# Row sums of the softmax: summed probabilities as weights against 64 columns of ones, in place of ones as weights, a copy and four transposes

## The chip, the cores and the metric

One core of a Trainium2 chip. The time is the device time of one execution in microseconds, as the median of the runs; a profiled execution is one more run, with a trace. TensorE multiplies, ScalarE, VectorE and GpSimd work element by element, SyncE issues the DMAs.

## The reference

The input x is 2 x 2048 x 256, f32. Two sublayers, each with a layer norm ahead and a residual added behind. The first is a tanh recurrence over 2048 tokens. The second is an attention with 8 heads of 64, whose values and outputs are mixed from 5 expert projections, 2 chosen a head and token:

```python
q = (x @ Wq).reshape(b, t, h, dh).transpose(0, 2, 1, 3)
k = (x @ Wk).reshape(b, t, h, dh).transpose(0, 2, 1, 3)
v = jnp.einsum('bthe,btek->bhtk', wv, xv)          # wv: top 2 of 5, sigmoid
scores = jnp.einsum('bhid,bhjd->bhij', q * scale, k)
probs = jax.nn.softmax(scores, axis=-1)
attn = jnp.einsum('bhij,bhjd->bihd', probs, v)
out = jnp.einsum('bthe,bthk,ekd->btd', mask_o, attn, Wo)
```

The change is in the softmax's denominators: the sum over the keys j of the exponentials, one number for each query i and head.

## The kernel before

The recurrence is done first, with the sequence cut in 64 pieces that run side by side, on 128x128 weights (lines 907 to 936). The attention follows, all f32. Its work is cut in 32 units: 2 batches x 4 pairs of heads x 4 chunks of 512 queries (NU = 32). A unit has 16 steps, one for each 128 keys, and the steps g and g + 1 make a block (BLOCK = 2), so a unit has 8 blocks, told apart by j = 0, 2, ... 14. Keys stand on the partitions, queries run along the row, and the two heads of a pair have a half each (h = 0 "low", h = 1 "high").

The order on each engine is written out by hand, block by block:

- TensorE (loop at line 1028): a score maximum for a later unit (`maximum`, L797), the scores of both steps (`scores`, L818, added onto what ScalarE put in PSUM), a second maximum, then what stands in BESIDE for this block, further maxima in the first units, then the products with the values for the two steps of the block before (`product`, L830). Work beside waits until the block's first exponential is done (`first_read`).
- ScalarE (line 1224): the exponentials of both steps (L1089), the copy of the query shift into the PSUM banks of the next block's first step (`seed`, L1117), the copies that belong to the work beside, and the seed of the next block's second step. The work beside uses the banks which that second seed overwrites, so this seed waits until they have been read (lines 1094 to 1110).
- VectorE (line 742): the maxima's reductions (L602) and the running sum of the low head's probabilities (`add_low`, L630, into sum_lo at the end of the unit). GpSimd does the same for the high head (`add_high`, L562, into sum_hi), mixes values and mixes outputs.
- SyncE issues all DMAs, in an order by step.

At the end of a unit sum_lo and sum_hi (128 x 512, a partial sum for each partition and query) still have to be summed over the partitions, and the result has to stand with the queries on the partitions, since the outputs are turned that way and then scaled. Before the change that takes, in the next unit:

- block j = 4, `sum_up` (L838): two matmuls with a 128x64 matrix of ones as weights and 512 moving columns, one for each half of the bank's partitions; each row of the result holds the sums. ScalarE copies the bank to sums_t (`keep_sums`, L1129).
- block j = 6, `turn_sums`: four 128x128 transposes of sums_t by TensorE (L844), into the "columns" bank; right behind them `turn_rows`, four transposes of the outputs o_t (also L844), which ScalarE copies to o_rows (L1141).
- block j = 8, `inverse` on VectorE: the reciprocal of 8 numbers a partition, read from the columns bank (L636), multiplied into the output gates (`chosen`, L643), which GpSimd's output mix waits for (L536).

The last unit's sums are made behind the loop (lines 1060 to 1069), with the last output rows. Each f32 matmul runs as two passes, each with its own weight load; a transpose is one pass.

Of the kernel before, what the change touches and what calls it, by code (L numbers as in the profile page):

```python
# [9 lines left out]
ACT = mybir.ActivationFunctionType  # L10
AX = mybir.AxisListType

P = 128
# [28 lines left out]
CH = 512  # L42
# [71 lines left out]
for _g in range(0, STEPS, BLOCK):  # L114
    _u, _j = divmod(_g, UNIT)
    _what = []
    if projection_in(_g):
        _what.append(("projection", PROJECTIONS[projection_in(_g)]))
    if _u and _j == 4:
        _what.append(("sums", _u - 1))  # L120
    if projected_in(_g):
        _what.append(("projected", projected_in(_g)[0]))
    if _u and _j == 6:
        _what += [("columns", _u - 1), ("rows", _u - 1)]
    if _u + 1 < BY_TENSOR and _j == (12 if _u else 14):
        _what += [("shift", _u + 1)] * 2
    _what += [("turned", f) for f in turned_in(_g)]
    BESIDE[_g] = _what
# [18 lines left out]
def layer(nc, x, wi_t, wh_t, bi, bh, wq, wk, w_tok, wo, out):  # L147
# [5 lines left out]
    with ExitStack() as ctx:  # L153
# [59 lines left out]
        o_rows = sb("o_rows", [P, 4, 2, DH])  # L213

        probs = [sb(f"probs{n}", [P, 2, CH]) for n in range(PBUF)]
        sum_lo, sums_t = sb("sum_lo", [P, CH]), sb("sums_t", [P, CH])
        sum_hi = [sb(f"sum_hi{n}", [P, CH]) for n in range(2)]

        mixed_v = sb("mixed_v", [P, 2, 2, E, DH])
        mixed_o = sb("mixed_o", [P, 2, 2, E, DH])  # L220
# [38 lines left out]
        shift_ready, shift_turned, shift_copied, seed_in = sems("shift_ready", "shift_turned", "shift_copied", "seed_in")  # L259
        shift_out, shift_in = sems("shift_out", "shift_in")  # L260
        s_full, exp_done, av_step, o_out = sems("s_full", "exp_done", "av_step", "o_out")
        lo_added, hi_added, summed_up, sums_kept, sums_turned = sems("lo_added", "hi_added", "summed_up", "sums_kept", "sums_turned")
        inv_known, inv_ready, o_turned, o_ready = sems("inv_known", "inv_ready", "o_turned", "o_ready")
        ident_copied = sem("ident_copied")
        xv_in, v_link, v_ready = sems("xv_in0", "xv_in1", "xv_in2"), sem("v_link"), sem("v_ready")
# [41 lines left out]
            return s_ps[2 + PROJECTIONS[key] % 2] if key in FIRST else beside("projection", PROJECTIONS[key])  # L307

        def sums_bank(u):
            return beside("sums", u) if u < NU - 1 else s_ps[0]  # L310

        def columns_bank(u):
            return beside("columns", u) if u < NU - 1 else s_ps[1]

        def rows_bank(u):
            return beside("rows", u) if u < NU - 1 else s_ps[0]
# [28 lines left out]
        with nc.Block() as block:  # L345
# [250 lines left out]
            def _(eng):  # L596
# [35 lines left out]
                def inverse(u):  # L632
                    p, c = divmod(u, NCH)
                    b, hp = divmod(p, PAIRS)
                    eng.wait_ge(sums_turned, u + 1)
                    v.reciprocal(inv[:], columns_bank(u)[:].rearrange("p (i h n) -> p i h n", i=4, h=2)[:, :, :, 0]  # L636
                                 ).then_inc(inv_known, 1)
                    eng.wait_ge(inv_known, u + 1)
                    if u:
                        eng.wait_ge(o_mixed, 2 * u)  # L640
                    else:
                        eng.wait_ge(gates_ready, JT // 4)
                    v.tensor_tensor(chosen[:], gates[:, B + b, 4 * c:4 * c + 4, 2 * hp:2 * hp + 2, :],  # L643
                                    inv[:].unsqueeze(3).to_broadcast([P, 4, 2, E]), ALU.mult).then_inc(inv_ready, 1)
# [97 lines left out]
                for g in range(0, STEPS + BLOCK, BLOCK):  # L742
                    u, j = divmod(g, UNIT)
                    for f in projected_in(g - BLOCK) if g else ():
                        finish(f)
                    if j == 8 and u:
                        inverse(u - 1)
                    ahead = maxima_in(g) if g < STEPS else ()
                    for m in ahead[0:1]:
                        maximum(m)  # L750
                    for step in range(max(g - BLOCK, 0), g):
                        add_low(step)
                    for m in ahead[1:]:
                        maximum(m)
                    if g == 4:
                        sigmoids(12)
                    elif g == 8:
                        choose(12)
# [5 lines left out]
            def _(pe):  # L764
# [69 lines left out]
                def sum_up(u):  # L834
                    pe.wait_ge(lo_added, (UNIT - 1) * (u + 1))
                    pe.wait_ge(hi_added, (UNIT - 1) * (u + 1))
                    for h, of in enumerate((sum_lo, sum_hi[u % 2])):
                        ins = mm(sums_bank(u)[HALVES[h], :], ones[:], of[:], start=True, stop=True)  # L838
                    ins.then_inc(summed_up, 1)

                def turn(bank, x):
# [2 lines left out]
                        ins = mm(bank[:, i * P:(i + 1) * P], x[:, i * P:(i + 1) * P], ident[:], start=(i == 0), stop=True,  # L844
                                 is_transpose=True, skip_group_check=True)
                    return ins

                def turn_sums(u):
                    pe.wait_ge(sums_kept, u + 1)
                    turn(columns_bank(u), sums_t).then_inc(sums_turned, 1)  # L850

                def turn_rows(u):
                    pe.wait_ge(o_out, u + 1)
# [174 lines left out]
                for g in range(0, STEPS, BLOCK):  # L1028
                    ahead = maxima_in(g)
                    for m in ahead[0:1]:  # L1030
                        maximum(m)
                    for step in (g, g + 1):
                        scores(step)
                    for m in ahead[1:2]:
                        maximum(m)
                    for n, (what, of) in enumerate(dict.fromkeys(BESIDE[g])):
                        first_read(g, 1 if what == "shift" else n)
                        if what == "projection":
                            project(list(PROJECTIONS)[of])
                        elif what == "sums":  # L1040
                            sum_up(of)
                        elif what == "columns":
                            turn_sums(of)
                        elif what == "rows":
                            turn_rows(of)
                        elif what == "turned":
                            turn_acc(of)
                        elif what == "shift":
                            spread_shift(of, shift_banks(of)).then_inc(shift_turned, 1)
                        elif what == "projected":  # L1050
                            for f in (of, of + 1):
                                project_rows(f)
                    for m in ahead[2:]:
                        maximum(m)
                    if g:
                        product(g - 2)
                        product(g - 1)
# [2 lines left out]
                sum_up(NU - 1)  # L1060
                for f in range(IN_TAIL, IN_TAIL + 2):
                    turn_acc(f)
                turn_sums(NU - 1)
                turn_rows(NU - 1)
                for f in range(IN_TAIL, IN_TAIL + 2):
                    project_rows(f)
# [5 lines left out]
            def _(act):  # L1072
# [18 lines left out]
                def seed(g):  # L1091

                    u = g // UNIT
                    if g % BLOCK:
                        act.wait_ge(exp_done, 2 * g - 4)
                        for what, of in BESIDE[g - 1 - BLOCK]:
                            if what == "projection":
                                act.wait_ge(kept, of + 1)
                            elif what == "sums":
                                act.wait_ge(sums_kept, of + 1)  # L1100
                            elif what == "columns":
                                act.wait_ge(inv_known, of + 1)
                            elif what == "rows":
                                act.wait_ge(o_ready, of + 1)
                            elif what == "shift":
                                act.wait_ge(shift_copied, of + 1)
                            elif what == "turned":
                                act.wait_ge(turned_out, of + 1)
                            elif what == "projected":
                                act.wait_ge(y_ready, of + 2)  # L1110
                    else:
                        act.wait_ge(exp_done, 2 * g)
                    if u < BY_TENSOR:
                        act.wait_ge(shift_copied, u + 1)
                    else:
                        act.wait_ge(shift_in, 16 * (u - BY_TENSOR + 1))
                    a(s_pair[pair_of(g)][:], shift_t[u % 2][:].bitcast(F32), ACT.Copy).then_inc(seed_in, 1)  # L1117

                def shift_over(u):
# [1 line left out]
                    if u >= 2:  # L1121
                        act.wait_ge(seed_in, seeds(UNIT * (u - 1) - 1))
                    a(shift_t[u % 2][:], shift_banks(u)[:], ACT.Copy).then_inc(shift_copied, 1)

                def keep_sums(u):
                    act.wait_ge(summed_up, u + 1)
                    if u:
                        act.wait_ge(sums_turned, u)
                    a(sums_t[:], sums_bank(u)[:], ACT.Copy).then_inc(sums_kept, 1)  # L1129

                def outputs_over(u):
                    act.wait_ge(av_step, UNIT * (u + 1))
# [91 lines left out]
                for g in range(0, STEPS, BLOCK):  # L1224
# [9 lines left out]
                    for what, of in dict.fromkeys(BESIDE[g]):  # L1234
                        if what == "projection":
                            keep(list(PROJECTIONS)[of])
                        elif what == "sums":
                            keep_sums(of)
                        elif what == "rows":
                            rows_over(of)  # L1240
                        elif what == "turned":
# [1 line left out]
                    if g + BLOCK + 1 < STEPS:  # L1243
                        seed(g + BLOCK + 1)
                outputs_over(NU - 1)
                keep_sums(NU - 1)
                for f in range(IN_TAIL, IN_TAIL + 2):
                    turned_over(f)
                rows_over(NU - 1)
# [33 lines left out]
```

## Time and profile before

| | us |
|---|---|
| median of 3 runs | 1607.07 (1605.76 to 1608.0) |
| profiled execution | 1606.4 |
| its span | 1604.6 |

The span runs from the first to the last instruction; the execution has 1.8 us around it. Engines in the profile: PE is TensorE's matmuls, PEld its weight loads (they overlap with PE), DVE is VectorE, ACT ScalarE, POOL GpSimd, SP SyncE. In a line of the timeline, "x8" says that eight like instructions are merged, the first number is the start of the first and the second how long the merged piece lasts; the square brackets have the engine's idle time before and who ended it. A matmul's recorded duration includes its way through the array, so starts, not durations, tell how fast they follow each other. All passes carry the line of the Python call that made them.

### The profile page before, as it was taken

To read this page: it belongs to the slowest core of one execution; us is meant where nothing else is said; L and a number is where in the kernel's file an instruction comes from. 1 tells how busy PE (TensorE), PEld (TensorE's weight loads), DVE (VectorE), ACT (ScalarE), POOL (GpSimd) and SP (SyncE) were. 2 spreads that over 40 slices of the span, in tenths; PEclk is the share of its full clock that TensorE was granted. 3 is DMA by queue.
4 is the path that set the end of the run, shared out by engine and by line. 5 is a ranking of instruction groups with operands and counts; after the bars stand their busy time and mean duration, and the time that the engine had idled before them with its cause. 6 is when DMAs were issued, how large, how long until landed. Compare 5 with 4: busy or idle time off the path is not lost.

```text
span 1604.6 us, 23741 instructions
## 1 busy us (share of the span) xinstructions
PE 1525.5 (95%) x7633; PEld 642.9 (40%) x7633; DVE 1044.2 (65%) x1377; ACT 1230.7 (77%) x1551; POOL 1314.0 (82%) x1200
## 2 busy tenths in 40 slices
PE   6989969999999999999999999999999999999997
PEld 5985433333333333333333333333333333333333
DVE  7106447777777777777777776676666677787632
ACT  3324627788888888888888888888888888898883
POOL 1006665989999999999999998888888889998766
PEclk9997979999999999999999999999999999999999
DMA  3005320101111111111111121110211111100112
GB/s 135 0 1 128 106 91 1 40 9 31 30 37 30 31 30 37 30 31 30 37 47 47 47 68 52 52 51 21 81 51 28 37 33 30 31 14 14 34 40 60
DMA packets 79686, 68.39 MB, mean 43 GB/s; under 512 B 34832, under 2 KB 74832, under 8 KB 79056
## 3 DMA queue, kind: packets, MB, share of 16 engines
q1 hardware_dynamic: 79568, 66.94, 14.8%
q8 instruction: 59, 0.97, 0.3%
q14 instruction: 59, 0.48, 0.1%
HBM read 50.55 MB, written 16.37 MB: 42 GB/s over the span
## 4 chain that ended last, share of the span: by engine, by line
PE 79%; ACT 10%; issue 4%; DVE 3%; POOL 3%; DMA 1%; ACTq 0%; SPq 0%; POOLq 0%; DVEq 0%
PE av L830 28%; PE s_ps L818 19%; PE mx_ps L797 9%; ACT probs L1089 9%; PE s_ps L781 7%; PE s_ps L911 3%; PE s_ps L922 3%; PE s_ps L884 2%; PE s_ps L838 2%; PE s_ps L844 2%; PE s_ps L989 2%; DVE tops L602 1%; PE s_ps L870 1%; POOL rank L482 1%; PE mx_ps L884 1%
## 5 line engine op out<-in xcount | busy, mean ns | idle before, releaser
L602 DVE TENSOR_REDUCE tops<-mx_ps 128x2 f32<-128x1024 f32 x512 | 625.1, 1221 | 334.3 <-PE mx_ps L797 331.3
L562 POOL TENSOR_TENSOR sum_hi<-sum_hi,probs 128x512 f32<-128x512 f32 x448 | 572.1, 1277 | 99.1 <-ACT probs L1089 86.4
L1089 ACT ACTIVATE probs<-s_ps 128x1024 f32<-128x1024 f32 x512 | 497.2, 1022 | 154.5 <-PE s_ps L818 94.7
L1117 ACT ACTIVATE s_ps<-shift_t 128x1024 f32<-128x1024 f32 x510 | 515.2, 1024 | 44.9 <-DVE y L651 21.0
L830 PE MATMUL av<-probs,v_sb 128*64 128x512 f32 x2048 | 492.1, 601 | 0.3 <-POOL v_sb L522 0.3
L818 PE MATMUL s_ps<-q_s,k_s 64*128 64x512 f32 x2048 | 490.6, 597 | 1.3 <-ACT s_ps L1117 1.3
L797 PE MATMUL mx_ps<-k_hi,q_hi 64*128 64x512 f32 x1024 | 294.7, 572 | 24.6 <-DVE tops L602 23.6
L630 DVE TENSOR_TENSOR sum_ps<-probs,sum_ps 128x512 f32<-128x512 f32 x416 | 287.2, 690 | 35.5 <-ACT probs L1089 16.1
L818 PEld LDWEIGHTS s_ps<-q_s,k_s 64*128 64x128 f32 x2048 | 180.6, 186 | 157.1 <-ACT s_ps L1117 111.3
L797 PEld LDWEIGHTS mx_ps<-k_hi,q_hi 64*128 64x128 f32 x1024 | 95.9, 184 | 343.8 <-DVE tops L602 233.6
L830 PEld LDWEIGHTS av<-probs,v_sb 128*64 128x64 f32 x2048 | 132.7, 136 | 250.3 <-issue 235.5
L506 POOL TENSOR_TENSOR mixed_v<-xv_c,gates 128x640 f32<-128x640 f32 x128 | 158.6, 1261 | 32.5 <-DMA xv_c<-xv_dram 20.7
L536 POOL TENSOR_TENSOR mixed_o<-o_rows,chosen 128x640 f32<-128x640 f32 x128 | 158.4, 1259 | 8.9 <-ACT o_rows L1141 4.0
L290 POOL TENSOR_TENSOR sm<-st 128x8 f32<-128x8 f32 (+1 forms) x5 | 1.0, 207 | 119.4 <-DVE st L729 118.8
L513 POOL TENSOR_TENSOR mixed_v<-mixed_v 128x512 f32<-128x512 f32 x64 | 82.1, 1283 | 0.5
L547 POOL TENSOR_TENSOR acc<-acc,mixed_o 128x640 f32<-128x640 f32 x48 | 74.3, 1547 | 0.2
L1164 ACT ACTIVATE h_t<-s_ps,bias 128x128 f32 (+1 forms) x96 | 30.1, 364 | 57.6 <-PE s_ps L922 56.6
L542 POOL TENSOR_TENSOR acc<-acc,mixed_o 128x640 f32<-128x640 f32 x48 | 74.1, 1543 | 0.2
L781 PE MATMUL s_ps<-xn_t,w_odd 128*64 128x512 f32 x256 | 62.0, 605 | 2.8
L781 PE MATMUL s_ps<-xn_t,w_even 128*64 128x512 f32 x256 | 62.0, 609 | 2.2
L519 POOL TENSOR_TENSOR v_sb<-mixed_v 128x256 f32<-128x256 f32 x64 | 51.2, 800 | 4.5 <-issue 0.4
L989 PE MATMUL s_ps<-w_tok_sb,xn_t 128*128 128x400 f32 x128 | 52.4, 536 | 0.0
(120 smaller groups left out, 1143.0 us busy)
## 6 DMA issues: line engine op xcount, KB each, us to landing
xv_c<-xv_dram SPq DMA_DIRECT2D x64, 320.0 KB, 3.1
shift_t<-shift_dram SPq DMA_DIRECT2D x29, 512.0 KB, 5.1
xv_dram<-tok_sb SPq DMA_DIRECT2D x32, 160.0 KB, 1.8
x_sb<-x SPq DMA_DIRECT2D x4, 1024.0 KB, 7.5
x_dram<-x_sb SPq DMA_DIRECT2D x8, 512.0 KB, 5.7
x<-x_dram SPq DMA_DIRECT2D x32, 128.0 KB, 2.3
out<-y SPq DMA_DIRECT2D x64, 64.0 KB, 2.1
acc_dram<-acc SPq DMA_DIRECT2D x4, 640.0 KB, 3.5
```

The lines of the kernel that those rows point to most:

```text
L506: linked(e.tensor_tensor(mixed_v[:, j], xv_c[t % 3][:, j].unsqueeze(1).to_broadcast([P, 2, E, DH]), gates[:, p // PAIRS, 2 * n + j, p % PA ...
L536: linked(e.tensor_tensor(mixed_o[:, j], o_rows[:, 2 * batch + j].unsqueeze(2).to_broadcast([P, 2, E, DH]), chosen[:, 2 * batch + j].unsque ...
L562: e.tensor_tensor(a, a0, x, ALU.add).then_inc(hi_added, 1)
L602: v.tensor_reduce(tops[:, u % 2, i, c, :], mx_ps[:], AX.X, ALU.max).then_inc(mx_free, 1)
L630: v.tensor_tensor(to[:], x, former, ALU.add).then_inc(lo_added, 1)
L781: ins = mm(bank_of(key)[half, :], w_pair[p % 2][:, k, 0 if what == "k" else 1, half], tokens[:, k, :], start=(k == 0), stop=(k == DC - 1))
L797: ins = mm(mx_ps[:, h, :], q_hi[u % SLOTS][HALVES[h], i * P:(i + 1) * P], k_hi[p % 2][HALVES[h], c * CH:(c + 1) * CH], start=True, stop=True)
L818: mm(s_ps[2 * pair_of(g) + h], k_s[p % 2][HALVES[h], j * P:(j + 1) * P], q_s[u % SLOTS][HALVES[h], :], start=False, stop=True, skip_group_ ...
L830: ins = mm(av[HALVES[h], :], v_sb[p % 2][:, j, h, :], probs[g % PBUF][:, h, :], start=(j == 0), stop=(j == UNIT - 1))
L989: last = mm(s_ps[t % B][:, 0:XV + GL], x2_t[:, k, t % B, t // B * P:(t // B + 1) * P], w_tok_sb[:, k, :], start=(k == 0), stop=(k == DC - 1))
L1089: a(probs[g % PBUF][:], s_pair[pair_of(g)][:], ACT.Exp, scale=SCALE).then_inc(exp_done, 2)
L1117: a(s_pair[pair_of(g)][:], shift_t[u % 2][:].bitcast(F32), ACT.Copy).then_inc(seed_in, 1)
```

## The change

`sum_up` now makes eight matmuls. The weights are 128x128 pieces of sum_lo and sum_hi, the moving operand is the 128x64 matrix of ones; output piece (i, h) is 128 queries by 64 equal columns and lands in columns (2i + h) x 64 of the bank, where the transposes had put it before. The copy to sums_t and the four transposes go, with their semaphores and the columns bank. VectorE's `inverse` reads the sums bank itself, a block earlier (j = 6), and the seed that overwrites this bank waits for it. In the block j = 6 only `turn_rows` is left, in the first bank instead of the second. A buffer of the same size keeps sums_t's place in SBUF (`unused_xn`).

```diff
     if _u and _j == 6:
-        _what += [("columns", _u - 1), ("rows", _u - 1)]
+        _what.append(("rows", _u - 1))
...
         def sums_bank(u):
-            return beside("sums", u) if u < NU - 1 else s_ps[0]
-
-        def columns_bank(u):
-            return beside("columns", u) if u < NU - 1 else s_ps[1]
+            return beside("sums", u) if u < NU - 1 else s_ps[1]
...
                 def inverse(u):
-                    eng.wait_ge(sums_turned, u + 1)
-                    v.reciprocal(inv[:], columns_bank(u)[:].rearrange("p (i h n) -> p i h n", i=4, h=2)[:, :, :, 0]
+                    eng.wait_ge(summed_up, u + 1)
+                    v.reciprocal(inv[:], sums_bank(u)[:].rearrange("p (i h n) -> p i h n", i=4, h=2)[:, :, :, 0]
...
-                    if j == 8 and u:
+                    if j == 6 and u:
                         inverse(u - 1)
...
                     for h, of in enumerate((sum_lo, sum_hi[u % 2])):
-                        ins = mm(sums_bank(u)[HALVES[h], :], ones[:], of[:], start=True, stop=True)
+                        for i in range(4):
+                            ins = mm(sums_bank(u)[:, (2 * i + h) * DH:(2 * i + h + 1) * DH], of[:, i * P:(i + 1) * P], ones[:],
+                                     start=(h == 0 and i == 0), stop=True, skip_group_check=True)
                     ins.then_inc(summed_up, 1)
...
-                def turn_sums(u):
-                    pe.wait_ge(sums_kept, u + 1)
-                    turn(columns_bank(u), sums_t).then_inc(sums_turned, 1)
...
                             elif what == "sums":
-                                act.wait_ge(sums_kept, of + 1)
-                            elif what == "columns":
                                 act.wait_ge(inv_known, of + 1)
...
-                def keep_sums(u):
-                    act.wait_ge(summed_up, u + 1)
-                    if u:
-                        act.wait_ge(sums_turned, u)
-                    a(sums_t[:], sums_bank(u)[:], ACT.Copy).then_inc(sums_kept, 1)
```

The calls of `turn_sums` and `keep_sums` in the loops and behind them go too.

## Rows read from the trace of the kernel before

**Rows 1.** The page: busy time (share, instructions), and the chain that ended last, by engine.
```profile
PE 1525.5 (95%) x7633; PEld 642.9 (40%) x7633; DVE 1044.2 (65%) x1377; ACT 1230.7 (77%) x1551; POOL 1314.0 (82%) x1200
...
PE 79%; ACT 10%; issue 4%; DVE 3%; POOL 3%; DMA 1%; ACTq 0%; SPq 0%; POOLq 0%; DVEq 0%
```

**Rows 2.** Windows: three blocks and a unit; length, busy by engine, clock, DMA share, GB/s.
```profile
831.52:836.82 5.30, 5.19 (x28) 1.82 (x25) 3.65 (x4) 4.30 (x6) 5.30 (x5) 1.00 0.13 46
836.82:842.27 5.45, 5.33 (x30) 2.40 (x28) 4.15 (x7) 4.59 (x6) 5.31 (x6) 1.00 0.04 0
842.27:846.62 4.35, 4.32 (x22) 1.58 (x20) 3.65 (x4) 3.58 (x5) 4.35 (x5) 1.00 0.06 1
819.24:859.68 40.44, 40.00 (x191) 14.45 (x190) 29.10 (x34) 35.36 (x40) 40.02 (x34) 1.00 0.16 47
```

**Rows 3.** Timeline of TensorE's matmuls, 830 to 847 us: start, length, line.
```profile
833.75 0.64 PE L838 MATMUL s_ps<-sum_lo,ones 128*64 128x512 f32 x1
...
834.66 1.89 PE L830 MATMUL av<-probs,v_sb 128*64 128x512 f32 x8
...
839.04 0.66 PE L844 MATMUL s_ps<-ident,sums_t 128*128 128x128 f32 x4
839.53 0.60 PE L844 MATMUL s_ps<-ident,o_t 128*128 128x128 f32 x4
840.06 1.94 PE L830 MATMUL av<-probs,v_sb 128*64 128x512 f32 x8
```

**Rows 4.** Timeline of ScalarE and of VectorE in the same stretch.
```profile
835.61 0.58 ACT L1129 ACTIVATE sums_t<-s_ps 128x512 f32<-128x512 f32 x1
836.27 1.03 ACT L1117 ACTIVATE s_ps<-shift_t 128x1024 f32<-128x1024 f32 x1
837.96 1.94 ACT L1089 ACTIVATE probs<-s_ps 128x1024 f32<-128x1024 f32 x2 [0.66 <-PE s_ps L818]
...
841.64 1.03 ACT L1117 ACTIVATE s_ps<-shift_t 128x1024 f32<-128x1024 f32 x1 [0.17 <-ACT o_rows L1141]
...
834.26 1.22 DVE L602 TENSOR_REDUCE tops<-mx_ps 128x2 f32<-128x1024 f32 x1
...
840.99 0.20 DVE L636 RECIPROCAL inv<-s_ps 128x8 f32<-128x8 f32 x1
```

**Rows 5.** Lines 838 and 844 alone: duration in ns, shortest, median, longest.
```profile
L838 PE MATMUL s_ps<-sum_lo,ones x64: 592/592/645, 303.0 to 1579.9; 128*64 128x512 f32 x64
...
L844 PE MATMUL s_ps<-ident,sums_t x128: 272/273/332, 309.7 to 1581.6; 128*128 128x128 f32 x128
```

**Rows 6.** Timeline of the recurrence, 60 to 63 us: matmuls, then weight loads.
```profile
59.76 1.06 PE L911 MATMUL s_ps<-xn_t,wi_sb 128*128 x8
60.65 1.06 PE L922 MATMUL s_ps<-h_t,wh_sb 128*128 x8
61.55 1.06 PE L911 MATMUL s_ps<-xn_t,wi_sb 128*128 x8
...
60.55 0.97 PEld L922 LDWEIGHTS s_ps<-h_t,wh_sb 128*128 128x128 f32 x8
```

**Rows 7.** Line 922 alone, as rows 5: a matmul of the recurrence.
```profile
L922 PE MATMUL s_ps<-h_t,wh_sb x376: 275/275/372, 20.2 to 113.2; 128*128 x176, 128*128 128x128 f32 x12
```

**Rows 8.** Timeline of TensorE's weight loads, 830 to 847 us.
```profile
839.04 0.43 PEld L844 LDWEIGHTS s_ps<-ident,sums_t 128*128 128x128 f32 x4 [0.55 <-ACT probs L1089]
```

**Rows 9.** Timeline of TensorE, 302 to 308 us: the first sums.
```profile
303.00 0.64 PE L838 MATMUL s_ps<-sum_lo,ones 128*64 128x512 f32 x1
...
304.79 0.51 PE L797 MATMUL mx_ps<-k_hi,q_hi 64*128 64x512 f32 x2 [0.71 <-DVE tops L602]
```

**Rows 10.** Timeline of TensorE, 1578 to 1583 us: the last sums.
```profile
1579.49 0.59 PE L838 MATMUL s_ps<-sum_lo,ones 128*64 128x512 f32 x1
...
1581.22 0.66 PE L844 MATMUL s_ps<-ident,sums_t 128*128 128x128 f32 x4
...
1582.24 1.08 PE L884 MATMUL mx_ps<-wo_sb,acc_t 128*64 128x256 f32 x8
```

More of the change, by code:

```diff
@@ L215, in layer @@
         probs = [sb(f"probs{n}", [P, 2, CH]) for n in range(PBUF)]
-        sum_lo, sums_t = sb("sum_lo", [P, CH]), sb("sums_t", [P, CH])
+        sum_lo = sb("sum_lo", [P, CH])
         sum_hi = [sb(f"sum_hi{n}", [P, CH]) for n in range(2)]
+        sb("unused_xn", [P, CH])
         mixed_v = sb("mixed_v", [P, 2, 2, E, DH])
@@ L261, in layer @@
         s_full, exp_done, av_step, o_out = sems("s_full", "exp_done", "av_step", "o_out")
-        lo_added, hi_added, summed_up, sums_kept, sums_turned = sems("lo_added", "hi_added", "summed_up", "sums_kept", "sums_turned")
+        lo_added, hi_added, summed_up = sems("lo_added", "hi_added", "summed_up")
         inv_known, inv_ready, o_turned, o_ready = sems("inv_known", "inv_ready", "o_turned", "o_ready")
@@ L1041, in _ @@
                             sum_up(of)
-                        elif what == "columns":
-                            turn_sums(of)
                         elif what == "rows":
@@ L1062, in _ @@
                     turn_acc(f)
-                turn_sums(NU - 1)
                 turn_rows(NU - 1)
@@ L1099, in seed @@
                             elif what == "sums":
-                                act.wait_ge(sums_kept, of + 1)
-                            elif what == "columns":
                                 act.wait_ge(inv_known, of + 1)
@@ L1236, in _ @@
                             keep(list(PROJECTIONS)[of])
-                        elif what == "sums":
-                            keep_sums(of)
                         elif what == "rows":
@@ L1245, in _ @@
                 outputs_over(NU - 1)
-                keep_sums(NU - 1)
                 for f in range(IN_TAIL, IN_TAIL + 2):
```

## The prediction

> **What bounds the kernel now.** I read first the shares of the page and the chain that ended last, then the attention stage in windows, then single instructions. TensorE is busy 95% of the span and carries 79% of the chain; ScalarE has 10% of it [rows 1]. So a microsecond on TensorE counts in most places, one on ScalarE only where TensorE waits for it.
>
> The attention stage is 32 units (one 512-query chunk of a head pair each) of eight blocks. The windows are cut where a block's first score matmul starts [rows 2]: the block with the sums lasts 5.30 us, the next one, with the two groups of transposes, 5.45, a block with nothing beside its work 4.35, a whole unit 40.43. The granted clock is 1.00, the upper level (2.4 GHz), in all of them. TensorE is busy 5.19 of 5.30 and 5.33 of 5.45, so what is taken from or given to it there is seen. ScalarE is busy 4.30 and 4.59 in the same blocks, and it sat idle 0.66 us ahead of its exponentials at 837.96 [rows 2, 4]: its copy of the sums, 0.58 us, lies beside TensorE's products.
>
> **What is taken away.** Per unit (the count 64 of the ones matmuls for each half, two passes a unit, gives 32 units [rows 5]):
>
> 1. The two matmuls with ones as weights. Each f32 matmul is two passes; the two halves of the columns run at the same time. From their start at 833.75 to the first product at 834.66 TensorE gives them 0.91 us [rows 3].
> 2. Four transposes of sums_t. They start at 839.04, those of o_t at 839.53: 0.49. The first of the eight is 332-273 = 0.06 longer (its weights are loaded in the open) [rows 5], and this falls on o_t once sums_t is gone. TensorE saves 0.43.
> 3. ScalarE's copy, 0.58 [rows 4]. It goes from under TensorE's products, so I count nothing for it.
>
> **What is added.** Eight f32 matmuls, 128x128 weights (the sums), 64 columns of ones moving: 16 passes, each with its own load of 128 weight columns. The stream of 64 columns is short; the load is not. No row shows a full-width load with so short a stream, so I bound it. The nearest row is the recurrence, f32 with 128x128 weights and 128 moving columns: groups of eight passes start at 59.76, 60.65 and 61.55, 0.894 us apart, 0.112 a pass, and eight loads run in 0.97 us beside them [rows 6]. The four transposes of o_t, with 128 columns moving as well, start 0.11 apart (0.60-0.27 = 0.33 for three steps [rows 3, 5]), so stream and load both come to about that, and halving the stream leaves the load. From below: the transposes' own loads, four in 0.43 with 0.14 for each, do not hold them up [rows 8]; were a sum's load as cheap, the pass would take half of 0.11, 0.056. From above: load and stream one behind the other, 0.11+0.056 = 0.167. I take 0.112, since same type, same weights, same width.
>
> 16 x 0.112 = 1.79. The first load lies open because the pass waits for the exponential: 372-275 = 0.10 in the recurrence's worst pass [rows 7]. The change from full-width weights back to the 64-column products costs too: the four of o_t hold TensorE 840.06-839.53 = 0.53, which is 0.09 more than 4 x 0.11, and the products' first load then lies open, 645-592 = 0.05 [rows 3, 5]. With 0.05 off for the last pass's shorter stream: 1.79+0.10+0.09+0.05-0.05 = 1.98. The ones matmuls ended in the same tiling as the products and paid none of this. **Sum block: 1.98-0.91 = +1.07.**
>
> **Who is late next.** In the transposes' block TensorE would need 5.45-0.43 = 5.02. ScalarE: its last copy of the shift (the seed) in that block ends at 841.64+1.03 = 842.67, 5.85 us after the block's first score matmul at 836.82; the second step's scores start some 0.05 behind a seed and 0.86 behind the first step's (two passes of 0.43; the products, passes of 512 columns too, take 1.89-0.59 = 1.30 for three [rows 3, 5]), so ScalarE's round is 5.85+0.05-0.86 = 5.04 [rows 2, 4]. The block comes to 5.04. **Transposes' block: -0.41.** If that gain did not come at all it would be 0; if all, -0.43.
>
> **The moved wait.** The bank of the sums is now free only when VectorE has read it (inv_known), one reciprocal. ScalarE waits for that ahead of the second seed of the sum block, and everything of ScalarE's next block is queued behind. VectorE is in the reduction that starts at 834.26 until 835.48. The sums would end at about 833.75+0.10+16x0.112+0.16 = 835.80, the reciprocal (0.20 [rows 4]) at 836.05, the seed would run 836.1 to 837.1. Before, it was to start at 836.27 [rows 4], behind the copy. It is needed by the second step's scores of the next block, 836.82+1.07+0.86 = 838.75: 1.6 us of cover, so nothing. The wait on inv_known at the later block goes, the inverse being done a block earlier; before, VectorE was through with it at 841.19 and the seed behind it started at 841.64, for o_rows [rows 4]. No DMA is issued from the moved step; SyncE's and GpSimd's queues keep their order. GpSimd is busy 40.02 of 40.44 in a unit [rows 2], but a longer unit gives it room.
>
> **Sum.** A regular unit: +1.07-0.41 = +0.66. The sums of 31 units are done inside the loop. In the first of these a further score maximum stands behind the sums and waits for VectorE: ones matmuls at 303.00, next maximum at 304.79, 0.88 behind the 0.91 of the sums [rows 9], so 0.2 stays of the 1.07, and the same wait in its next block swallows the saving: +0.2. The other 30: 30 x 0.66 = 19.8. The last unit's sums are in the tail, between 1579.49 and the output products at 1582.24 [rows 10]. The switch of tiling and the open load put the start 0.2 later; 1.79 takes the place of 0.91; the transposes of sums_t, 0.49, go: +0.6. Together 19.8+0.2+0.6 = 20.6 us.
>
> The profiled execution took 1606.4, its span 1604.6; the median of the runs is 1607.07, 0.04% more. With 20.6: span 1625.2, profiled execution 1627.0, median **1627.7 us, 1.3% slower**.
>
> **A rule of the skill.** The loads of the recurrence lie beside matmuls of the same full-height weights: loads 60.55 to 61.52, matmuls 60.65 to 61.71 [rows 6]. The Trainium skill, "TensorE: Matmul & The Clock Gate", section "The mechanism", says that weight loads overlap with matmuls in flight only when the row group differs; here it doesn't differ, and the trace does not agree. By that rule the sum would be rival B's.
>
> **Rivals.**
> B. Loads and streams go one after the other once the stream is shorter than the load. For it: no row shows this shape. Against: the same loads overlap fully at 128 columns [rows 6]. Price: 16 x (0.167-0.112) = +0.88 a unit, 31 x 0.88 = 27, so 1655.
> C. The load of the sums is as cheap as that of a transpose, and the pass takes 0.056. The sum block then gets 16 x 0.056+0.19 = 1.09 in place of 0.91, +0.18, less 0.41: -0.23 a unit, 30 of them -6.9, and -0.3 at the tail: **1600, faster**. The point from which this decides is the pass at which 16 passes+0.19 = 0.91+0.41, that is 0.071; 0.112 is far on the other side. For it: transposes are f32 and full width as well and an open load costs them 0.06 [rows 5]. Against: the recurrence's loads are those of a plain f32 matmul, and they come at 0.112.
> D. In between, 0.085 a pass, where the recurrence's 0.112 is set by its stream of 128 columns and the load is somewhat shorter than it: 16 x 0.085+0.19 = 1.55, +0.64-0.41 = +0.23 a unit, 7, so 1614.
> E. The wait for the reciprocal becomes the bound: VectorE has put a reduction (1.22) in front of it and the seed comes a reduction later. Speaks for it: VectorE is 3.65 of 5.30 busy [rows 2]; against: 1.6 us of cover. If it came anyway it would cost up to 0.4 in each of 30 units, 12: 1640.
> F. The saving in the transposes' block is not seen at all, because ScalarE's round turns out 0.4 longer than I read: 30 x 0.41 = 12, again 1640.
>
> **Numbers.** Forecast 70%, B 7%, C 5%, D 7%, E 4%, F 7%. The forecast's own range is 1620 to 1635: 0.007 a pass less is -3.5 us, the open loads and switches may be off by 0.15 a unit, 4.6 us either way, the saving by a few hundredths. Taking in D and part of E and F, the range for 8 in 10 is 1614 to 1638; B and C lie outside. A measurement of this kernel tells 0.2% (3.2 us) from no change. Faster by more: C, 5%. Within it: a pass of 0.066 to 0.078 (+-0.10 a unit around 0.071), 3% of D's 7. Slower: the rest, 92%.
>
> **What would show it.** In the changed kernel's trace: 16 passes a unit at the sums' line, about 0.112 apart, 1.9 to 2.0 us to the first product; a sum block near 6.37 and a transposes' block near 5.04, other blocks unchanged at 4.35; a unit near 41.1; TensorE's clock at 1.00 as before; no idle time of ScalarE or TensorE that ends at the reciprocal, other than in the first units. Wrong would be: passes at 0.056 or 0.167 (C, B), a seed that starts behind the reciprocal later than the scores need it (E), a transposes' block that stays near 5.45 (F).

## The result, and the profile after

The changed kernel takes 1626.99 us (median of 4 runs, 1626.46 to 1627.63) against 1607.03 before: ratio 1.0127, 95% interval 1.0113 to 1.0141, 20 us slower. Forecast were 1627.7.

The busy times of the page after; the columns are busy time, share of the span, instructions.

```profile
PE 1548.6 (95%) x7889; PEld 678.5 (42%) x7889; DVE 1062.8 (65%) x1377; ACT 1214.7 (75%) x1519; POOL 1313.7 (81%) x1200
```

Against [rows 1], TensorE has 256 passes more and is busy 23 us longer; ScalarE has its 32 copies less and is busy 16 us less. Only the first matters for the time. (The chain of waits adds up to some 11% of the span in this page, so it isn't used for after.)

Windows of the changed kernel in the unit that answers to [rows 2], again cut at a block's first score matmul: the block with the sums, the block with the transposes, the next one, the whole unit. Columns as there.

```profile
839.82:846.18 6.36, 6.24 (x38) 3.41 (x36) 4.85 (x6) 4.26 (x5) 6.36 (x7) 1.00 0.09 31
846.18:851.20 5.02, 4.91 (x27) 1.95 (x24) 3.83 (x5) 3.76 (x5) 4.32 (x5) 1.00 0.00 0
851.20:855.55 4.35, 4.35 (x22) 1.50 (x20) 3.65 (x4) 3.92 (x5) 4.35 (x4) 1.00 0.11 1
827.54:868.61 41.07, 40.66 (x199) 15.51 (x198) 30.25 (x34) 34.84 (x39) 40.09 (x34) 1.00 0.16 45
```

The sum block went from 5.30 to 6.36, the transposes' block from 5.45 to 5.02, the plain block stayed, the unit went from 40.44 to 41.07, all at the upper clock.

TensorE's timeline of the same two blocks, with the loads of the sums' weights at the end (start, length, line):

```profile
842.05 1.10 PE L837 MATMUL s_ps<-ones,sum_lo 128*128 128x64 f32 x8
842.99 1.06 PE L837 MATMUL s_ps<-ones,sum_hi 128*128 128x64 f32 x8
843.98 1.94 PE L828 MATMUL av<-probs,v_sb 128*64 128x512 f32 x8
...
848.40 0.66 PE L844 MATMUL s_ps<-ident,o_t 128*128 128x128 f32 x4
848.99 1.94 PE L828 MATMUL av<-probs,v_sb 128*64 128x512 f32 x8
...
842.05 0.97 PEld L837 LDWEIGHTS s_ps<-ones,sum_lo 128*128 128x128 f32 x8 [0.55 <-ACT probs L1082]
842.93 0.97 PEld L837 LDWEIGHTS s_ps<-ones,sum_hi 128*128 128x128 f32 x8
```

The sums take 1.93 us (842.05 to 843.98) where the ones matmuls took 0.91 [rows 3]; eight loads of full-width f32 weights last 0.97, as in the recurrence [rows 6]. ScalarE and VectorE at the moved wait:

```profile
842.56 1.22 DVE L600 TENSOR_REDUCE tops<-mx_ps 128x2 f32<-128x1024 f32 x1
...
844.08 0.21 DVE L634 RECIPROCAL inv<-s_ps 128x8 f32<-128x8 f32 x1 [0.30 <-PE s_ps L837]
844.33 1.00 DVE L641 TENSOR_TENSOR chosen<-gates,inv 128x40 f32<-128x40 f32 x1
844.37 1.03 ACT L1108 ACTIVATE s_ps<-shift_t 128x1024 f32<-128x1024 f32 x1 [0.41 <-DVE inv L634]
```

ScalarE does wait for the reciprocal, 0.41 us here and 14.1 us in 31 places of the whole trace. But the seed is through at 844.37+1.03 = 845.40, and the scores that need it start at 846.18+0.86 = 847.04: 1.6 us of cover, and no cost. An idle time with a named releaser is not yet a loss.

### The profile page after: what moved, and what is told of

Its sections match the earlier page's. It is cut to its first block and busy times, and to the rows that moved or that the text cites. A ratio compares the mean times of both kernels' runs of the same rounds, so it can differ in the third digit from the quotient of the medians.

```text
span 1625.3 us, 24128 instructions
## 1 busy us (share of the span) xinstructions
PE 1548.6 (95%) x7889; PEld 678.5 (42%) x7889; DVE 1062.8 (65%) x1377; ACT 1214.7 (75%) x1519; POOL 1313.7 (81%) x1200
## 5 line engine op out<-in xcount | busy, mean ns | idle before, releaser
L907 PE MATMUL s_ps<-xn_t,wi_sb 128*128 (+1 forms) x384 | 52.4, 282 | 1.7 <-DVE xn_t L666 0.9
```

## The experiments

Seven kernels, each timed against the kernel before. All start from the changed kernel.

### How long the moving operand is: 8 and 128 columns

```diff
-ins = mm(sums_bank(u)[:, (2*i+h)*DH:(2*i+h+1)*DH], of[:, i*P:(i+1)*P], ones[:], ...)
+ins = mm(sums_bank(u)[:, (2*i+h)*DH:(2*i+h)*DH+8], of[:, i*P:(i+1)*P], ones[:, 0:8], ...)      # 8
+ins = mm(sums_bank(u)[:, i*P:(i+1)*P], of[:, i*P:(i+1)*P],
+         ones[:].unsqueeze(1).to_broadcast([P, 2, DH]), ...)                                      # 128
```

> The changed kernel with 8 columns of ones moving in each of the eight matmuls in place of 64; same weights, same count of passes and loads, same result (only the first column is read). Theory (the weight load sets the pace): passes stay 0.112 us apart, the sum block stays 6.36, time as the changed kernel, 1627 (1624 to 1629). Rival (the stream of the moving columns counts): 16 passes a unit get cheaper by up to 0.047 each, 0.75 a unit, 23 us in all, 1604.

> The changed kernel with 128 columns of ones moving in each of the eight matmuls in place of 64 (both halves' sums are added into the same columns, so the result is scaled by wrong numbers); weights, passes and loads unchanged. Theory (the load sets the pace until the stream is as long): passes stay at 0.112, only the last one's stream shows, 0.03 to 0.05 a unit, 1628 (1626 to 1630). Rival (load and stream add up in part): up to 16 x 0.055 = 0.9 a unit, 1655.

Measured: 1628.25 us with 8 columns (ratio to before 1.0140, 1.0123 to 1.0157), 1628.01 with 128 (1.0130, 1.0113 to 1.0147). Both medians are 1.0 to 1.3 us above that of the changed kernel, the ranges of the runs overlap (1626.58 to 1629.9 and 1626.51 to 1630.09, against 1626.46 to 1627.63), and both are inside what was expected. (The kernel with 8 columns leaves the other columns of its bank unwritten, and its result is not the same, which its expectation had missed. The likely cause is that later scores in those columns are then not added onto the seed; no run isolates it. The count and order of its instructions are those of the changed kernel.) The timelines show what the medians can't. With 8 columns:

```profile
841.98 1.06 PE L837 MATMUL s_ps<-ones,sum_lo 128*128 128x8 f32 x8
842.90 1.04 PE L837 MATMUL s_ps<-ones,sum_hi 128*128 128x8 f32 x8
843.86 1.94 PE L828 MATMUL av<-probs,v_sb 128*64 128x512 f32 x8
```

With 128 columns:

```profile
843.97 1.16 PE L837 MATMUL s_ps<-ones,sum_lo 128*128 128x128 f32 x8
844.97 1.06 PE L837 MATMUL s_ps<-ones,sum_hi 128*128 128x128 f32 x8
845.95 1.94 PE L828 MATMUL av<-probs,v_sb 128*64 128x512 f32 x8
```

The sums take 1.88, 1.93 and 1.98 us with 8, 64 and 128 columns: 0.05 a step, which is one pass's stream, not sixteen. Sixteen times fewer columns save nothing else. The load paces the passes (that it is the load's width, and not a fixed cost of a pass, is shown by the next kernel). In this place too, load and stream of full-height weights lie side by side: one after the other, 128 columns would have cost 16 x 0.056 = 0.9 us more than 64. The Trainium skill, "TensorE: Matmul & The Clock Gate", section "The mechanism", has loads overlap with matmuls in flight only when the row group differs; these runs don't agree. The same section also lets the engine pull a load ahead of matmuls in flight when it goes to the background weight buffer; with that the runs agree, though they don't show whether a load took that way. The Trainium skill's section "LDWEIGHTS (loading the stationary operand)" on the same page gives a load the number of its columns over 1.2 as nanoseconds, which makes an estimate of 107 for 128. The runs' pace of 0.112 us a pass is 5% above it.

### The load made narrower: two pieces side by side

```diff
 for i in range(4):
-    ins = mm(sums_bank(u)[:, (2*i+h)*DH:(2*i+h+1)*DH], of[:, i*P:(i+1)*P], ones[:], ...)
+    for c, half in enumerate(HALVES):
+        ins = mm(sums_bank(u)[half, (2*i+h)*DH:(2*i+h+1)*DH],
+                 of[:, i*P+c*DH:i*P+(c+1)*DH], ones[:], ...)
```

> Each 128x128 weight piece of the sums is cut in two pieces of 64 columns that go to the two halves of the result's partitions, 32 passes in 16 pairs, the tiling that the products use. Theory (the load sets the pace, and 64-column loads of the two halves run side by side, as those of the ones matmuls did): a pair each 0.056 us, no change of tiling towards the products, sums 0.95 in place of 1.98 us, sum block 5.33, unit 40.05, time 1594 to 1598, faster than both kernels. Rival (a pass has a fixed cost of about 0.11 whatever its load): 1.8 us for the sums, only the change of tiling is saved, 1621. A second limit may show: GpSimd is busy 40.0 us in each unit.

Measured: 1596.1 us, ratio to the kernel before 0.9943 (0.9925 to 0.9962): 31 us under the changed kernel and faster than both. The same numbers are computed. Timeline of its TensorE, matmuls and then loads:

```profile
828.99 0.69 PE L838 MATMUL s_ps<-ones,sum_lo 128*64 128x64 f32 x16
829.51 0.64 PE L838 MATMUL s_ps<-ones,sum_hi 128*64 128x64 f32 x16
829.97 1.89 PE L828 MATMUL av<-probs,v_sb 128*64 128x512 f32 x8
...
828.99 0.55 PEld L838 LDWEIGHTS s_ps<-ones,sum_lo 128*64 128x64 f32 x16 [0.56 <-ACT probs L1084]
829.45 0.55 PEld L838 LDWEIGHTS s_ps<-ones,sum_hi 128*64 128x64 f32 x16
```

And its windows, sum block, transposes' block, unit:

```profile
826.76:832.13 5.37, 5.25 (x54) 2.48 (x52) 4.05 (x6) 4.25 (x5) 5.37 (x5) 1.00 0.23 63
832.13:837.15 5.02, 4.91 (x27) 1.95 (x25) 3.83 (x5) 3.76 (x5) 5.02 (x6) 1.00 0.01 3
814.48:854.55 40.07, 39.65 (x214) 14.60 (x214) 29.95 (x34) 34.83 (x39) 39.65 (x34) 1.00 0.16 47
```

Twice the instructions, 32 passes, in half the time: 0.98 us for 1.93, 0.058 a pair (the second eight pairs, 829.51 to 829.97, in 0.46). The two halves of the columns load side by side: singly read, the two loads of a pair start 0.007 us apart and the pairs 0.058. That also puts the issue of the instructions out as what sets the pace. The products behind them, in the same tiling, last 1.89 as behind the ones matmuls [rows 3] and not 1.94. The sum block is 5.37 for 6.36, the unit 40.07. GpSimd, busy 39.65 of it, has not become the bound.

The same with 8 columns moving (edit: as above, `ones[:, 0:8]` into 8 columns):

> The kernel with the weight pieces cut in two, with 8 columns of ones moving in place of 64; the bank's other columns are left unwritten, which changes what later scores are added to, not the work. Theory (the 64-column load sets the pace there too): pairs stay 0.056 apart, 1594 to 1596. Rival (there the stream of 64 columns sets it): pairs down to what the issue allows, say 0.03, 0.4 a unit, 1583.

Measured: 1596.2 us, 0.9938 (0.9922 to 0.9955). Nothing is gained by the shorter stream; the rival's 1583 is out. The load paces this one too; the 0.03 by which the sums are shorter (0.95) comes back in the products (1.92 for 1.89):

```profile
829.95 0.64 PE L838 MATMUL s_ps<-ones,sum_lo 128*64 128x8 f32 x16
830.43 0.62 PE L838 MATMUL s_ps<-ones,sum_hi 128*64 128x8 f32 x16
830.90 1.92 PE L828 MATMUL av<-probs,v_sb 128*64 128x512 f32 x8
```

### The two parts apart

```diff
-for i in range(4):
-    ins = mm(sums_bank(u)[:, (2*i+h)*DH:(2*i+h+1)*DH], of[:, i*P:(i+1)*P], ones[:], ...)
+ins = mm(sums_bank(u)[HALVES[h], :], ones[:], of[:], start=True, stop=True)
```

> The changed kernel with the old two matmuls (ones as weights, 512 columns moving) in place of the eight: the copy and the four transposes stay away, VectorE reads the untransposed bank, so the result is scaled by wrong numbers; the order and count of everything else is that of the changed kernel. Theory (the two parts of the change add up: +1.07 a unit for the sums, -0.43 for the transposes, 0 for the copy): sum block 5.29, transposes' block 5.02 to 5.04, time 13 below the kernel before, 1594 (1592 to 1596). Rival (the removal gives nothing by itself, the gain hangs on the longer sums): 1607.

Measured: 1594.27 us, 0.9923 (0.9907 to 0.994), 12.5 under the kernel before. The result is scaled by wrong numbers here, since the sums are not turned. The removal is worth its 0.43 a unit without any longer sums. Its timeline, from the score matmuls of the sum block to those two blocks on:

```profile
826.83 1.88 PE L816 MATMUL s_ps<-q_s,k_s 64*128 64x512 f32 x8
...
832.11 1.88 PE L816 MATMUL s_ps<-q_s,k_s 64*128 64x512 f32 x8
...
837.13 1.50 PE L816 MATMUL s_ps<-q_s,k_s 64*128 64x512 f32 x6
```

5.28 and 5.02 us. From here to the changed kernel it is +32.7 us by the longer sums alone, some 1.07 in each of 30 units and the rest in the first sums and the tail. -12.5 and +32.7 make the 20 of the change. The split version, which does turn the sums, is 1.8 us above this one, which doesn't.

### The copy that was taken away

```diff
+def copy_beside(u):
+    act.wait_ge(summed_up, u + 1)
+    ...
+    a(spare[:], o_t[:], ACT.Copy).then_inc(sums_kept, 1)     # where keep_sums stood
```

> The changed kernel with a copy of 128x512 on ScalarE put back where the copy of the sums was (it copies another tile, nothing reads it). Theory (the copy lay beside TensorE's products): no change against the changed kernel, 1627 (1625 to 1629). Rival (taking the copy away was worth something): up to 0.58 a unit, 18 us, 1645.

Measured: 1627.72 us, 1.0126 (1.0109 to 1.0143). ScalarE's timeline:

```profile
846.27 0.63 ACT L1121 ACTIVATE spare<-o_t 128x512 f32<-128x512 f32 x1
846.81 1.01 ACT L1108 ACTIVATE s_ps<-shift_t 128x1024 f32<-128x1024 f32 x1
849.51 1.02 ACT L1082 ACTIVATE probs<-s_ps 128x1024 f32<-128x1024 f32 x1 [1.70 <-issue]
```

With the copy back, 0.63 us of work a unit, ScalarE still idles 1.70 us ahead of its exponentials. In the kernel before, too, the copy can have cost next to nothing: without it, and with the same ones matmuls, the sum block is 5.28 against 5.30 [rows 2]. An engine that waits for another gains nothing from less work.

### The cover of the moved wait, used up

```diff
-if j == 6 and u:
-    inverse(u - 1)
 for m in ahead[0:1]:
     maximum(m)
+if j == 6 and u:
+    inverse(u - 1)
```

> The changed kernel with VectorE's reciprocal one reduction later (behind the first maximum of the block j = 6), so that the seed which waits for it comes later. Theory (the moved wait costs nothing in the changed kernel because of 1.6 us of cover, and would cost once that is used up): reduction from 838.1 to 839.3 in the clock of the unit looked at, seed from 839.6, scores and the exponential behind it 1.5 to 1.9 late: 46 to 60 us more, 1673 to 1687. Rival (nothing hangs on this seed): 1627.

Measured: 1697.32 us (1689.29 to 1700.8), 1.0552 (1.0518 to 1.0586), 70 us over the changed kernel: the direction was right, the size 10 us and more too small. Windows of its transposes' block in two units and of a stretch in the first of them, and its TensorE and the reciprocal there:

```profile
875.96:884.32 8.36, 6.67 (x27) 2.43 (x24) 4.25 (x7) 5.56 (x6) 5.12 (x5) 0.80 0.06 0
1339.23:1346.02 6.79, 5.10 (x26) 1.89 (x24) 4.25 (x7) 4.68 (x6) 2.69 (x3) 1.00 0.02 0
...
878.66:882.00 3.34, 3.33 (x12) 1.52 (x14) 1.57 (x2) 2.30 (x3) 1.60 (x2) 0.55 0.00 0
```
```profile
871.82 1.10 PE L837 MATMUL s_ps<-ones,sum_lo 128*128 128x64 f32 x8
...
877.31 0.20 DVE L634 RECIPROCAL inv<-s_ps 128x8 f32<-128x8 f32 x1
...
878.66 1.78 PE L816 MATMUL s_ps<-q_s,k_s 64*128 64x512 f32 x4 [1.69 <-ACT s_ps L1108]
879.45 1.43 PE L795 MATMUL mx_ps<-k_hi,q_hi 64*128 64x512 f32 x2
880.80 1.11 PE L844 MATMUL s_ps<-ident,o_t 128*128 128x128 f32 x4
```

Where the clock stays at 1.00 the block takes 6.79 for 5.02, +1.77, inside what was expected. In the other the granted clock is 0.80 over the block: behind the same 1.69 us of idle time TensorE runs at its lower level (1.2 GHz) for a while (the stretch from 878.66 has a granted clock of 0.55), four transposes take 1.11 in place of 0.66, and the block takes 8.36. The expected sum had the wait but not the clock. In the trace 30 such blocks have the idle time. In 12 the granted clock is 0.80, and they take 8.35 to 8.44 us; in 18 it is 1.00, and 16 of these take 6.79 or 6.80. The clock of the whole run goes with its time: 0.979 in the shortest (1689.29 us), 0.975, 0.973 and 0.971 in the longest (1700.8). So the number of these blocks seems to differ from run to run, though only one run has a trace, and the runs spread over 11 us, where those of the changed kernel spread over 1.2.

## What of the prediction held, step by step

- **TensorE bounds the stage.** Shown: taking 0.43 from it gave 12.5 us, adding 0.63 to ScalarE nothing. (The unit that the prediction puts at 40.43 reads 40.44 in [rows 2], which changes nothing.)
- **A pass is paced by its load, 0.112.** Shown three times, by the timeline, by 8, 64 and 128 columns, and by loads of half the width at 0.058. Rivals B (0.167), C (0.056) and D (0.085) are out.
- **The sums, 1.98 with the products' open load, +1.07.** The block gave 6.36-5.30 = +1.06. The small terms hold in size, but one stood at the wrong pass. To the first product it is 1.93, which is the forecast's 1.79+0.10+0.09-0.05; the products' open load, 0.05, shows behind it (1.94 for 1.89). The 0.05 for the shorter stream was taken off the last pass and is saved ahead of it: the first eight passes take 844.97-843.97 = 1.00 with 128 columns and 842.99-842.05 = 0.94 with 64, that is some 0.10 and 0.05 over 8 x 0.112, while the second eight take 0.98 and 0.99, the 0.89 and all 0.09 of the change of tiling.
- **The transposes' block, -0.41 by ScalarE's round.** It came to 5.02, TensorE's own 5.45-0.43, so ScalarE did not hold it up by 0.02. The forecast had taken the start of the last seed from the kernel before, 841.64-836.82 = 4.82 behind the block's first score, with 0.17 of idle time ahead of it [rows 4]. In the changed kernel it starts 850.92-846.18 = 4.74 behind, with no such idle time, so ScalarE's round is 4.74+1.03+0.05-0.86 = 4.96. Rival F (no saving) is out.

```profile
850.92 1.03 ACT L1108 ACTIVATE s_ps<-shift_t 128x1024 f32<-128x1024 f32 x1
```

- **The copy, nothing.** Shown in the changed kernel by the copy put back, and in the kernel before by the 5.28 against 5.30 above.
- **The moved wait, nothing with 1.6 us of cover.** The cost is shown from both sides: in the changed kernel the wait is there and costs nothing, and with the cover gone it costs 1.77 a unit and more. But one of the signs that the prediction named failed: it wanted no idle time of ScalarE that ends at the reciprocal outside the first units, and there is some in all 31. Its own working had this idle time in it, since it started the seed at 836.1, behind the reciprocal, and had taken away the copy that kept ScalarE busy from 835.61 on [rows 4]. Rival E's mechanism is real; its price of up to 0.4 a unit is not tested, as the reciprocal starts 877.31-871.82 = 5.49 behind the sums in that kernel and 844.08-842.05 = 2.03 in the changed one, a shift of far more than the one reduction (1.22) that E had in mind. What E had no term for is the clock.
- **The first sums, +0.2.** From the sums to the next maximum are 1.93 us in the timeline of after against 1.79 in [rows 9], +0.14:

```profile
303.60 1.10 PE L837 MATMUL s_ps<-ones,sum_lo 128*128 128x64 f32 x8
...
305.53 0.51 PE L795 MATMUL mx_ps<-k_hi,q_hi 64*128 64x512 f32 x2
```

- **The tail, +0.6.** From the sums to the output products are 3.02 us against 2.75 [rows 10], +0.27, and the start of the sums was to be 0.2 late on top. From the first of the 16 products ahead to the sums are 3.59 us (1599.94-1596.35) against 3.48 (1579.49-1576.01), +0.11. So the tail gave +0.4, 0.2 less than forecast. Lines of after:

```profile
1596.35 3.65 PE L828 MATMUL av<-probs,v_sb 128*64 128x512 f32 x16
...
1599.94 1.10 PE L837 MATMUL s_ps<-ones,sum_lo 128*128 128x64 f32 x8
...
1602.96 2.81 PE L880 MATMUL mx_ps<-wo_sb,acc_t 128*64 128x256 f32 x24
```

And one of before:

```profile
1576.01 3.65 PE L830 MATMUL av<-probs,v_sb 128*64 128x512 f32 x16
```

With the measured steps the sum is 30 x (1.06-0.43) + 0.1 + 0.4 = 19.4; the two spans differ by 20.7 (1625.3-1604.6) and the medians by 20.0. Of the 1.3 us that are left in the spans, 0.6 lie ahead of the attention, where the two kernels do the same: their first score pass starts at 239.2 in before and at 239.8 in after (first and last start in the lines below). In the other runs' traces it starts anywhere from 238.8 to 241.4. The other 0.7 are not placed. The score line of before:

```profile
L818 PE MATMUL s_ps<-q_s,k_s x2048: 587/589/1057, 239.2 to 1575.5; 64*128 64x512 f32 x187
```

And of after:

```profile
L816 PE MATMUL s_ps<-q_s,k_s x2048: 587/589/1057, 239.8 to 1595.8; 64*128 64x512 f32 x187
```

The mechanism was right and so was the size of its main term. That the forecast came within 0.7 us of the median is in part luck: its terms add up to 1.2 more than the measured steps, and what is not placed has about the same size.

## What to carry to other kernels

Count a matmul with few moving columns by its weight load, not by its stream (here f32, 128 weight columns and 8 to 128 moving: 0.112 us a pass): putting the wide tensor on the weights' side and shrinking the other saves nothing below the load's own width. Where the weights must be wide, cut them over the column halves, so that two loads run side by side, and keep the tiling of the neighbours. A wait that moves costs by the cover left behind it; measure that cover, since beyond it TensorE's clock can fall too, as it did in 12 blocks of 30.

## What was not expected of the hardware

Behind the same idle time, 1.68 to 1.69 us, the granted clock stayed at 1.00 in 18 blocks and fell in 12, at a further 1.6 us each (8.36 against 6.79). The other point was expected of its run, but no row of the kernel before showed it: 32 passes of half width took half the time of 16 of full width, 0.98 against 1.93 us, so at 0.058 us a pair the count of instructions was not yet a limit.
